# Two linear attentions: queries stationary in the state products, selector products for the transposes, and an order of work of its own for each stage

## What was changed

The state products keep the queries as the stationary operand and move the state, 144 columns, so that their result has tokens on the partitions and lies compactly in bank 7. The own products stay transposed in bank 6; after the copy to `oT` they are added to bank 7 by products with a selector matrix (`compact`) instead of transposes. The new state's products go to bank 7 too, so that the score banks no longer wait for them. Scores, masks and own products come in two halves. The spread (`Qbd`) and the turned queries (`qcs`) go from VectorE to GpSimd. Each stage has an order of its own on each engine.

```diff
+        compact = sb("compact", [P, 4 * (HD + 1)], scope=early)
...
+        EACH = HEADS * (HD + 1)
+        CONTEXT = PS[:, 7, 0:EACH].rearrange("p (h v) -> p h v", v=HD + 1)
+
+        def la_queries_pe(pe, i, n, cosine):
             pe.wait_ge(a_ht, n + 2)
+            pe.wait_ge(a_qf, n + 1)
+            pe.wait_ge(a_kf, n + 1)
...
+        def la_tokens_pe(pe, i, n, cosine):
...
-        def la_scores_pe(pe, i, n, older):
-            pe.wait_ge(a_stm, n + 1)
-            for q in range(4):
+        def la_scores_pe(pe, i, n, part, older):
+            if part == 0:
+                pe.wait_ge(a_kf, n + 2)
+                pe.wait_ge(a_qf, n + 2)
+                pe.wait_ge(a_bd, n + 2)
+                if older:
                     pe.wait_ge(a_done, n - 2 + 2)
+            pe.wait_ge(a_pm, 2 * n + part)
+            for q in (2 * part, 2 * part + 1):
...
         def la_earlier_pe(pe, i, n, kinds):
-            pe.wait_ge(a_oc, n + 1)
+            pe.wait_ge(a_ctx, n + 1)
             pe.wait_ge(a_state, n + 1)
             pe.wait_ge(a_qcs, n + 2)
-            for q in range(4):
-                for c in range(kinds):
-                    mm = pe.matmul(PS[:, 6, q * P:(q + 1) * P],
-                                   state[:, c, 4 * q:4 * q + 4, :].rearrange("p h v -> p (h v)"),
-                                   qcs[:, c, :], start=(q == 0 and c == 0), stop=False, skip_group_check=True)
+            for c in range(kinds):
+                mm = pe.matmul(CONTEXT, qcs[:, c, :], state[:, c, :, 0:HD + 1], start=(c == 0), stop=False,
+                               skip_group_check=True)
...
-        def la_own_pe(pe, i, n, kinds):
+        def la_own_pe(pe, i, n, part):
+            if part == 0:
+                pe.wait_ge(a_oc, n + 1)
+                pe.wait_ge(a_v, n + 2)
+            pe.wait_ge(a_pm, 2 * n + 2 + part)
+            for h in range(8 * part, 8 * part + 8):
...
+        def la_new_pe(pe, i, n, kinds):
             pe.wait_ge(a_ktok, n + 2)
+            pe.wait_ge(a_v, n + 2)
             for c in range(kinds):
-                mm = pe.matmul(PS[:, 2, c * w:(c + 1) * w], ktok[:, c, :], vaug[:, :, 0:HD + 1], start=True, stop=True)
+                mm = pe.matmul(PS[:, 7, (c + 1) * EACH:(c + 2) * EACH], ktok[:, c, :], vaug[:, :, 0:HD + 1], start=False, stop=True,
+                               skip_group_check=True)
...
         def la_otok_pe(pe, i, n):
             pe.wait_ge(a_oc, n + 2)
-            pe.wait_ge(a_ctx, n + 1)
+            pe.wait_ge(a_stm, n + 2)
             for q in range(4):
-                mm = pe.transpose(PS[:, 7, q * P:(q + 1) * P], oT[:, q, :], ident[:, :])
+                mm = pe.matmul(PS[:, 7, q * 4 * (HD + 1):(q + 1) * 4 * (HD + 1)], oT[:, q, :], compact[:, :],
+                               start=False, stop=(q == 3), skip_group_check=True)
...
+        def la_spread_pool(pool, i, n):
+            wait_apart(pool, a_qf, n + 2)
+            wait_apart(pool, a_s, 4 * n + 1)
+            pool.tensor_tensor(Qbd[:, :, :], qf[:, :].unsqueeze(1).broadcast_to([P, 4, P]),
+                               hmask[:, :].unsqueeze(2).broadcast_to([P, 4, P]), ALU.mult).then_inc(a_bd, 1)
+        def la_turn_pool(pool, i, n, cosine):
+            wait_apart(pool, a_in, n + 1)
+            if cosine:
+                for c in range(2):
+                    ins = pool.tensor_tensor(qcs[:, c, :], qf[:, :], crow[:, c, ds((i % TPB) * P, P)], ALU.mult)
+            else:
+                ins = pool.tensor_copy(qcs[:, 0, :], qf[:, :])
+            ins.then_inc(a_qcs, 1)
...
+    k["compact"] = (rows[:, None] == (np.arange(4)[:, None] * VW + np.arange(HD + 1)).reshape(1, -1)).astype(f)
```

More of the change, by code:

```diff
@@ L289, in build @@
             (wo0[:, :], a["out_w"]), (cols0[:, :], a["cols0"]), (hmask[:, :], a["hmask"]), (hold[:, :], a["hold"]),
-            (hm9[:, :, :], a["hm9"]),
+            (hm9[:, :, :], a["hm9"]), (compact[:, :], a["compact"]),
             (cmask[:, :, :], a["cmask"]), (ccol[:, :, :], a["ccol"]),
@@ L469, in la_earlier_pe @@
         def la_earlier_pe(pe, i, n, kinds):
-            pe.wait_ge(a_oc, n + 1)
+            pe.wait_ge(a_ctx, n + 1)
             pe.wait_ge(a_state, n + 1)
             pe.wait_ge(a_qcs, n + 2)
-            for q in range(4):
-                for c in range(kinds):
-                    mm = pe.matmul(PS[:, 6, q * P:(q + 1) * P],
-                                   state[:, c, 4 * q:4 * q + 4, :].rearrange("p h v -> p (h v)"),
-                                   qcs[:, c, :], start=(q == 0 and c == 0), stop=False, skip_group_check=True)
-            mm.then_inc(a_in, 1)
-        def la_own_pe(pe, i, n, kinds):
[L483 to L486, removed]
+            for c in range(kinds):
+                mm = pe.matmul(CONTEXT, qcs[:, c, :], state[:, c, :, 0:HD + 1], start=(c == 0), stop=False,
+                               skip_group_check=True)
+            mm.then_inc(a_in, 1)
+        def la_own_pe(pe, i, n, part):
[4 more added lines that the diff above has]
+            for h in range(8 * part, 8 * part + 8):
                 r = VW * (h % 4)
                 mm = pe.matmul(PS[r:r + VW, 6, (h // 4) * P:(h // 4 + 1) * P], vaug[:, h, :], Pm[:, h, :],
-                               start=False, stop=(h == HEADS - 1), skip_group_check=True)
-            mm.then_inc(a_o, 1)
+                               start=True, stop=True)
+            if part == 1:
+                mm.then_inc(a_o, 1)
+        def la_new_pe(pe, i, n, kinds):
             pe.wait_ge(a_ktok, n + 2)
+            pe.wait_ge(a_v, n + 2)
             for c in range(kinds):
-                mm = pe.matmul(PS[:, 2, c * w:(c + 1) * w], ktok[:, c, :], vaug[:, :, 0:HD + 1], start=True, stop=True)
+                mm = pe.matmul(PS[:, 7, (c + 1) * EACH:(c + 2) * EACH], ktok[:, c, :], vaug[:, :, 0:HD + 1], start=False, stop=True,
+                               skip_group_check=True)
             mm.then_inc(a_st, 1)
@@ L508, in la_ctx_pe @@
                 pe.wait_ge(a_pm, 2 * (n + 1) + 2)
+            else:
+                pe.wait_ge(a_done, n - 1 + 2)
             pe.transpose(PS[:, 3, 0:P], ctxt[:, :], ident[:, :]).then_inc(a_ct, 1)
[L511 to L529, removed]
-                act.wait_ge(a_qk, n + 2)
[L531 to L539, removed]
+        def la_ht_act(act, i, n):
+            act.wait_ge(a_kv, n + 1)
+            act.activation(ht[:, :], XSF[:, ds(i * P, P)], ACT.Copy).then_inc(a_ht, 1)
@@ new lines, in la_qf_act, with la_kf_act, la_abs_act @@
+        def la_qf_act(act, i, n):
+            act.wait_ge(a_qk, n + 2)
+            act.wait_ge(a_bd, n + 1)
+            act.wait_ge(a_qcs, n + 1)
+            act.activation(qf[:, :], PS[:, 0, 0:P], ACT.Relu, bias=bqk0[:, 0:1]).then_inc(a_qf, 1)
+        def la_kf_act(act, i, n):
+            act.wait_ge(a_qk, n + 2)
+            act.wait_ge(a_s, 4 * n + 1)
+            act.activation(kf[:, :], PS[:, 0, P:2 * P], ACT.Relu, bias=bqk0[:, 1:2]).then_inc(a_kf, 1)
+        def la_abs_act(act, i, n, part):
+            if part == 0:
+                act.wait_ge(a_exp, n - NT + 1)
+                act.wait_ge(a_qk, n + 2)
@@ L558, in la_mask_dve, with la_exp_act @@
-        def la_mask_dve(dve, i, n, cosine):
-            dve.wait_ge(a_o, n + 1)
[L560 to L565, removed]
+        def la_exp_act(act, i, n):
+            act.wait_ge(a_abs, 2 * (n - NT) + 2)
+            act.wait_ge(a_ln, n - NT + 1)
+            act.activation(spe[:, :, :], spa[:, :, :], ACT.Exp, scale=-1.0).then_inc(a_exp, 1)
@@ new lines, in la_ln_act, with la_copy_act @@
+        def la_ln_act(act, i, n):
+            act.wait_ge(a_exp, n - NT + 2)
+            act.wait_ge(a_ktok, n + 1)
+            act.wait_ge(a_kf, n + 1)
+            act.wait_ge(a_qsp, n - NT + 1)
+            act.activation(spl[:, :, :], spe[:, :, :], ACT.Ln, bias=1.0).then_inc(a_ln, 1)
+        def la_copy_act(act, i, n):
+            act.wait_ge(a_o, n + 2)
+            act.wait_ge(a_ot, n + 1)
+            act.activation(oT[:, :, :].rearrange("p a t -> p (a t)"), PS[:, 6, :], ACT.Copy).then_inc(a_oc, 1)
@@ new lines, in la_done_act, with la_mask_dve @@
+        def la_done_act(act, i, n, cosine):
+            act.wait_ge(a_ct, n + 2)
+            dst = XSA if cosine else H
+            act.activation(dst[:, ds(i * P, P)], PS[:, 3, 0:P], ACT.Copy).then_inc(a_done, 1)
+        def la_mask_dve(dve, i, n, q, cosine):
+            dve.wait_ge(a_o, n + 1)
+            dve.wait_ge(a_s, 4 * n + 2 * q + 3)
+            dve.tensor_tensor(Pm[:, 8 * q:8 * q + 8, :],
+                              PS[:, 2 + 2 * q:4 + 2 * q, :].rearrange("p b (h t) -> p (b h) t", t=P),
+                              cmask[:, 0 if cosine else 1, :].unsqueeze(1).broadcast_to([P, 8, P]),
+                              ALU.mult).then_inc(a_pm, 1)
@@ L567, in la_norm_dve @@
         def la_norm_dve(dve, i, n):
             dve.wait_ge(a_ot, n + 2)
[L570 to L571 removed]
```

(192 more changed lines are left out.)

5 lines of the change are left out of this document (removed).

## The computation

```python
# layer 0 (cosformer): q, k, v = split(x @ qkv_w + qkv_b); per head, position l
q_, k_ = relu(q), relu(k)
q_cos, q_sin = q_ * cos_w, q_ * sin_w            # k_cos, k_sin likewise
kv_c = cumsum(k_cos (x) v)                       # outer products, summed over l
context = q_cos . kv_c + q_sin . kv_s
norm = q_cos . cumsum(k_cos) + q_sin . cumsum(k_sin)
output = context / (norm + 1e-6)                 # then @ out_w + out_b

# layer 1: q, k, v = x @ Wq.T, ...; g = sigmoid(x @ Wg.T + bg)
qf = softplus(q) * (g + 1e-6);  kf = softplus(k)
out = (qf . cumsum(kf (x) v)) / (qf . cumsum(kf) + 1e-6)   # then @ Wo.T
```

## Baseline

| What | us |
|---|---|
| Median of 3 runs (4404.42 to 4410.96) | 4408.6 |
| Profiled execution, its own time | 4410.09 |
| Span of its profile | 4408.3 |
| Stretch 69 to 319 us (cosine stage): TensorE / VectorE / ScalarE / GpSimd busy | 219.72 / 187.04 / 55.91 / 0.00 |
| Stretch 745 to 1020 us (with the softplus stage): the same | 218.50 / 203.04 / 112.19 / 7.27 |
| One cosine tile, VectorE: division of the output by the norm (L571 to L576, first start to last end) | 0.78 |
| the same, VectorE: turned queries (L598, two) | 0.49 |
| the same, VectorE: values (L621) / keys (L624, two) | 0.28 / 0.60 |
| the same, TensorE: own products (L488, 32 passes) | 1.08 |
| the same, TensorE: token projection (L450, L451), start to end | 1.03 |

### Profiler output for the unedited kernel

One profiled execution on the slowest core, in us unless ns is written; L12 is line 12 of the kernel. 1 busy time (PEld: TensorE's weight loads), 2 busy tenths in 40 slices (PEclk: granted clock), 3 DMA queues, 4 the chain that ended last, 5 costly groups with the idle time before them and its releaser, 6 DMA issues.

```text
span 4408.3 us, 167738 instructions
## 1 busy us (share of the span) xinstructions
PE 3993.1 (91%) x68056; PEld 2791.3 (63%) x68248; DVE 3099.2 (70%) x4050; ACT 2605.9 (59%) x3841; POOL 2016.0 (46%) x2046
## 2 busy tenths in 40 slices
PE   6887677776899999999999999999999999999998
PEld 4662223553667777777777776777767777677776
DVE  4761333785777777777777777777777777777775
ACT  3223344433566666666666666666666666666665
POOL 0000000004556665666656665666666665666653
PEclk9998899998999999999999999999999999999998
DMA  2000111000222223222232223222232222322222
GB/s 89 0 0 0 39 57 58 0 0 24 69 58 60 64 72 76 57 66 58 72 76 59 65 58 80 68 65 59 63 80 63 65 57 67 77 69 60 62 61 58
DMA packets 144600, 246.17 MB, mean 56 GB/s; under 512 B 36064, under 2 KB 38880, under 8 KB 143136
## 3 DMA queue, kind: packets, MB, share of 16 engines
q1 hardware_dynamic: 144544, 245.41, 21.5%
HBM read 41.72 MB, written 2.23 MB: 10 GB/s over the span
## 4 chain that ended last, share of the span: by engine, by line
PE 77%; ACT 9%; issue 7%; DVE 5%; POOL 1%; DMA 1%; SPq 0%; DVEq 0%; ACTq 0%; POOLq 0%; PEldq 0%
PE PS L943 19%; PE PS L981 12%; PE PS L1047 8%; PE PS L1037 6%; PE PS L1022 6%; PE PS L1301 3%; PE PS L1319 3%; PE PS L1310 2%; ACT sqk L1063 2%; ACT OTs L1085 2%; ACT pT L1080 2%; PE PS L466 2%; PE PS L1015 2%; PE PS L1289 1%; PE PS L488 1%
## 5 line engine op out<-in xcount | busy, mean ns | idle before, releaser
L1187 DVE TENSOR_TENSOR m<-PS,ropel 128x1024 f32<-128x1024 f32 x768 | 904.7, 1220 | 529.5 <-ACT sqk L1058 386.8
L943 PE MATMUL PS<-Wqkv,xt 128*128 128x512 f32 x2304 | 1091.7, 596 | 33.3 <-DVE wmask L1739 22.4
L1248 POOL TENSOR_TENSOR m<-m,rqk 128x1024 f32<-128x1024 f32 x384 | 731.4, 1925 | 259.7 <-ACT rqk L1103 259.7
L1241 POOL TENSOR_TENSOR m<-m 128x512 f32<-128x512 f32 x384 | 489.0, 1273 | 789.2 <-DVE m L1187 789.2
L943 PEld LDWEIGHTS PS<-Wqkv,xt 128*128 128x128 f32 x2304 | 395.6, 192 | 314.4 <-issue 291.1
L981 PEld LDWEIGHTS PS<-ident,m 128*128 128x128 f32 x3072 | 360.3, 141 | 211.8 <-issue 210.7
L1242 POOL TENSOR_TENSOR m<-m 128x512 f32<-128x512 f32 x384 | 488.6, 1272 | 0.0
L1177 DVE TENSOR_REDUCE ss<-sqk 128x16 f32<-128x1024 f32 x384 | 448.7, 1210 | 0.0
L981 PE MATMUL PS<-ident,m 128*128 128x128 f32 x3072 | 399.1, 273 | 7.1 <-DVE ssub L1198 6.1
L1047 PEld LDWEIGHTS PS<-OTs,Wo 128*128 128x128 f32 x3072 | 375.0, 193 | 14.5 <-issue 4.0
L1047 PE MATMUL PS<-OTs,Wo 128*128 128x128 f32 x3072 | 377.1, 276 | 1.3 <-issue 1.3
(11 more groups left out here) (219 smaller groups left out, 6848.0 us busy)
## 6 DMA issues: line engine op xcount, KB each, us to landing
Vp<-vst SPq DMA_DIRECT2D x1152, 128.0 KB, 2.4
Vp<-vst SPq DMA_DIRECT2D x768, 64.0 KB, 2.0
weight<-spread SPq DMA_DIRECT2D x8, 2048.0 KB, 7.0
Wqkv<-in_Wqkv SPq DMA_DIRECT2D x18, 512.0 KB, 5.3
Wo<-in_Wo SPq DMA_DIRECT2D x6, 512.0 KB, 4.8
X<-in_xT SPq DMA_DIRECT2D x1, 2048.0 KB, 8.8
out_xT<-X SPq DMA_DIRECT2D x8, 256.0 KB, 2.8
W<-in_W SPq DMA_DIRECT2D x6, 341.0 KB, 2.7
```

The costliest lines, as they stand in the source:

```text
L943: mm = pe.matmul(PS[:, bank + j, :], x, Wqkv[:, c0:c0 + GW], start=True, stop=True)
L1187: ins = dve.tensor_tensor(heads(product[:, k, :], DH), heads(two_banks((BQ, BK)[k]), DH), table, ALU.mult)
L1241: pool.tensor_tensor(r[:, :, 0:mid], r[:, :, 0:mid], w[:, :, mid:DH], ALU.add)
L1248: pool.tensor_tensor(r, r, rqk[:, half, k * HEADS:(k + 1) * HEADS].unsqueeze(2).broadcast_to([P, HEADS, DH]), ALU.mult).then_inc((t_rotq, ...
```

## Timing with the edit

| | kernel before | changed kernel |
|---|---|---|
| Median, us | 4409.18 (4404.42 to 4410.96, 4 runs) | 4553.41 (4550.08 to 4561.32, 4 runs) |
| Span of the profiled execution | 4408.3 | 4550.9 |
| Cosine stage, first to last store of a tile | 81.2 to 312.7: 231.5 | 85.6 to 315.4: 229.8 |
| Softplus stage, start to last store | 785.9 to 1015.9: 230.0 | 791.7 to 1161.9: 370.2 |
| Softplus stage, first to last store of a tile | 803.9 to 1015.9: 212.0 | 820.4 to 1161.9: 341.5 |

A forecast was written before the change was run, and what follows sets the result against it. A loop through TensorE and VectorE was taken to set the tile period in both attention stages; savings of 54 us (cosine) and 17 us (softplus) took 4408.6 - 71 to 4338 us, range 4312 to 4375 us.

The forecast's parts named there:

- TensorE's own sum, 5.5 us, is close behind: Cosine stage: TensorE's own work per tile was put at 5.5 us, just under the 5.9 us loop.
- a loop through VectorE of 5.9 us: Cosine stage: scores, masks, values, division, own products and projection were to set a tile of 5.9 us, against 7.6 before.
- The price of half of the scores (1.05 us): Score products split in two: each half was to take 1.05 us, costing TensorE about 0.8 us more.
- the 54 us forecast: Cosine stage: the saving claimed over 32 tiles, (7.6 - 5.9) x 32 = 54 us.
- The softplus loop of 6.3 us: Softplus tile: 2.2 us to the token projection, logarithm 2.0, VectorE 0.6, GpSimd's spread 1.3, hand-overs 0.2; 6.84 before.
- 17 us below: Softplus stage: the saving claimed over 32 tiles, 0.5 x 32 = 17 us.
- The strongest way to the other side: Both stages: GpSimd needs 2.5 us per spread and closes both loops, tiles near 7.5 us, 4427 us; slower had chance 0.03.
- The state products: Cosine tile: moving 144 columns instead of 4 x 128 for each kind was to cut 1.95 us to about 0.5 us.

## Afterwards

### Why the prediction was wrong

The prediction was 4338 us, faster by 71; the time is 4553 us, slower by 144. Point by point:

- **The clock had no term at all.** The sum took every TensorE duration at full clock, as the profile before shows it. In the changed kernel the granted clock of the softplus stage was 0.62 instead of 0.97, and a tile took 341.5 / 31 = 11.0 us on average instead of the predicted 6.3. This is the main cause of the outcome: with three extra products for each tile in that stage, whose result nobody reads, the clock was 0.97 again, the stage from first to last store took 243.4 us instead of 341.5, and the kernel 4446 us instead of 4553. From first to last store the stage had grown from 212.0 to 341.5 us; at least 98 of these 130 us are the clock, since the extra products can only cost time themselves.
- **"TensorE's own sum, 5.5 us, is close behind"** was the step that failed in the cosine stage. The prediction took a loop through VectorE of 5.9 us for what sets the tile. The price of half of the scores (1.05 us) was right, it measured 1.06. But TensorE's list measured 7.29 us at full clock without any wait for another engine, and it sets the tile. From start to start it is two halves of the scores 2.12, selector products 1.01, queries 0.64, own products 1.15, state products 0.61, transpose and new state 0.70 and tokens 1.06 us. The two halves apart cost 2.12 us where all four products together had cost 1.19, the selector products 1.01 us where the four transposes had cost 0.49. Instead of the 54 us forecast the stage gained 1.7 (231.5 to 229.8 us from first to last store); some microseconds of that are a clock of 0.96 where it had been 1.00. With the halves put side by side the period was 6.39 us and the stage 195.6 us, 36 us below the kernel before.
- **The softplus loop of 6.3 us** had the right members but for one, and sizes too small. In the kernel with the extra products, at full clock, it is 8.07 us: TensorE is through the first half, the queries, the second half and the token projection after 3.3 us, where 2.2 were forecast; from there VectorE has the queries ready after 2.9 us instead of 2.6, with the step for the new state ahead of them, which the sum left out; GpSimd's spread with its hand-overs takes 1.9 us (1.04 and 0.8) instead of 1.5. With the halves side by side and the same extra products the tile is 7.00 us. So the split costs 1.07 us for each tile or 31 us for the stage even at full clock (243.4 against 212.6), and with the halves side by side at full clock the stage is where the kernel before had it (212.6 against 212.0), not 17 us below.
- **The split and the clock work on each other.** At the low clock each half shows as 2.08 us in place of 1.13. With the halves side by side and nothing added the clock is 0.86 and the stage 234.7 us, so that there the low clock costs only 22 us (234.7 against 212.6 with the extra products), against 98 with the halves apart. The two together account for the growth of the stage: 0.6 + 31 + 98 = 130 us.
- **The strongest way to the other side** named GpSimd, with 2.5 us for a spread. It took 1.04 us, and on the kernel before the move of this work to GpSimd alone changed nothing (ratio 1.0002, 0.9992 to 1.0011). The real way to the other side, the clock, was not seen.
- **The state products** got cheaper about as forecast: 0.61 us start to start for a cosine tile instead of 1.78. VectorE was relieved by less than the 32 x 1.18 = 38 us that the two moved steps make: its busy time in the cosine stage fell from 187.04 to 161.85 us. Neither was what the tile waited for.

What stays open is which of the new pieces takes the clock from TensorE. It is not GpSimd's part alone (clock 0.99 on the kernel before), and not narrow state products alone (0.99). The new products together with GpSimd's part brought the clock of the stage to 0.79 in the old order of steps and to 0.86 in the new one, both with the halves of the scores side by side; with the halves apart it fell to 0.62. So the step from 0.86 to 0.62 is the split, and the one from 0.97 to 0.86 stays open. The selector products in place of the transposes, and two wide passes in place of eight for the state, were not tried one by one.

### What to carry to other kernels

Once TensorE has no wait left in a tile, a split that puts its steps apart is paid in full, so add up its list from start to start in the order it will run, and not only the loop through the engine that looked full before. A change of TensorE's products and their order can also cost it its clock; where the stage before ran at the full clock, give the fall a term and a chance of its own, and test it by adding products whose result nobody reads: if the granted clock rises and the stage gets shorter, the clock was a cause.

### What the runs showed of the hardware

- TensorE's granted clock had a mean of 0.62 over 370 us although, once the loop ran, its longest wait for another engine was 0.9 us and it showed as busy for 333 of the 370 us. It had been at full clock for the products ahead of the stage (1.00 from 780 to 790 us). Ahead of the first product of the stage TensorE stood idle for 3.14 us, in both kernels, and both started the stage at the low level (0.63 up to 800 us before, 0.51 after); from 800 to 840 us the kernel before had 1.00 and the changed one 0.59. In the cosine stage the changed kernel's clock had a mean of 0.96 from 90 to 270 us with TensorE busy for all 180 us. So neither busy time nor short waits in the profile tell that the clock will hold; the kernel before held 0.97 in the softplus stage with 179 busy of 230 us.
- Products on 32 rows and products on 128 rows did not overlap. The weight load behind a group of scores, with no engine to wait for, stood idle for 0.76 us at full clock and 1.50 us at the low one. Two of the four score products cost 1.06 us from start to start, all four together 1.07 to 1.19. The Trainium skill says in "TensorEngine Tiling (Array Packing)", section Key Properties, that changing the tiling mode drains the TensorE; the trace agrees, with these 0.76 us.
- A pass with 128 x 128 weights took 1.70 / 16 = 0.106 us with 36 moving columns, and hardly more with 128 (1.78 us for 16). The Trainium skill, "TensorE: Matmul & The Clock Gate", section LDWEIGHTS (loading the stationary operand), gives a weight load as about its columns / 1.2 in ns, by which 107 ns is an estimate for 128; the trace agrees with its 0.106 us. At 0.106 us a pass the eight selector passes of 36 columns would cost 0.85 us and the four transposes of one pass each 0.42 us; they measured 1.01 and 0.49.
